# A selective-scan stage with tiles of two states by 512 steps in place of tiles of sixteen states by 64

**Profiler page.** One profiled execution on the slowest core, in us unless ns is written; L12 is line 12 of the kernel. 1 busy time (PEld: TensorE's weight loads), 2 busy tenths in 40 slices (PEclk: granted clock), 3 DMA queues, 4 the chain that ended last, 5 costly groups with the idle time before them and its releaser, 6 DMA issues. The chain is left out here.

```text
span 1128.1 us, 11486 instructions
## 1 busy us (share of the span) xinstructions
PE 1026.7 (91%) x3344; PEld 573.9 (51%) x3344; DVE 759.3 (67%) x987; ACT 733.6 (65%) x1424; POOL 661.7 (59%) x566
## 2 busy tenths in 40 slices
PE   7999999774998998998997997979998679999998
PEld 3458888521453453453453452634533434478886
DVE  5624444431789689689599898996896847245444
ACT  5568888576966655665665857756650035588886
POOL 0344444320879579678678797996789600644443
PEclk9999999985889589588598998995857969999999
DMA  6220211210112111111111111111111142102020
GB/s 192 76 76 1 85 46 49 96 58 0 57 38 75 38 50 63 39 57 56 40 57 56 58 57 57 63 68 39 57 56 63 49 151 75 53 24 85 1 94 10
DMA packets 28415, 66.66 MB, mean 59 GB/s; under 512 B 5344, under 2 KB 5600, under 8 KB 28096
## 3 DMA queue, kind: packets, MB, share of 16 engines
q1 hardware_dynamic: 28352, 65.92, 17.3%
HBM read 63.42 MB, written 2.49 MB: 58 GB/s over the span
## 5 line engine op out<-in xcount | busy, mean ns | idle before, releaser
L1290 DVE TENSOR_TENSOR_SCAN h<-decay,ps_m 128x1024 f32<-128x1024 f32 x128 | 292.6, 2286 | 15.0 <-PE ps_m L828 8.9
L828 PE MATMUL ps_m<-g,su 80*128 80x512 f32 x512 | 296.1, 715 | 1.4 <-POOL g L1095 1.1
L439 POOL TENSOR_TENSOR hidden_low_f<-hidden_f,hidden_high_f 128x512 fp32r<-128x512 f32 x96 | 123.9, 1291 | 164.0 <-ACT hidden_f L399 164.0
L995 ACT ACTIVATE decay<-delta,aneg 128x256 f32<-128x256 f32 x512 | 212.8, 494 | 4.3 <-DVE delta L1203 3.2
L1124 POOL TENSOR_TENSOR hc_for_vector<-h,cb 128x1024 f32<-128x1024 f32 x80 | 196.6, 2458 | 20.1 <-DVE u L1212 15.3
L828 PEld LDWEIGHTS ps_m<-g,su 80*128 80x128 f32 x512 | 108.1, 225 | 141.4 <-issue 132.3
L537 DVE TENSOR_TENSOR hidden_low_f<-ps_f,hidden_high_f 128x512 fp32r<-128x512 f32 x96 | 66.4, 691 | 141.2 <-ACT ps_f L396 141.2
L1095 POOL TENSOR_TENSOR g<-kern,bt 64x512 f32<-64x512 f32 x128 | 138.2, 1081 | 15.4 <-ACT bt L962 14.8
L1124 POOL TENSOR_TENSOR hc_for_pe<-h,cb 128x1024 f32<-128x1024 f32 x48 | 116.2, 2422 | 5.5
L1006 ACT ACTIVATE su<-ps_m 64x256 f32<-64x256 f32 x64 | 23.8, 372 | 134.9 <-PE ps_m L821 101.8
L1156 POOL TENSOR_TENSOR carry_in<-decay,h 128x16 f32<-128x16 f32 x112 | 33.7, 301 | 114.4 <-DVE h L1290 111.0
(11 more groups left out here) (147 smaller groups left out, 1706.2 us busy)
## 6 DMA issues: line engine op xcount, KB each, us to landing
cb<-c_scratch SPq DMA_DIRECT2D x64, 512.0 KB, 3.6
gates_spread_f<-g_scratch SPq DMA_DIRECT2D x64, 256.0 KB, 4.7
w_f<-in_w SPq DMA_DIRECT2D x32, 256.0 KB, 5.9
x_res<-in_x SPq DMA_DIRECT2D x4, 256.0 KB, 3.6
x_scratch<-x_res SPq DMA_DIRECT2D x4, 256.0 KB, 4.8
decay<-in_conv_w SPq DMA_DIRECT2D x1, 1024.0 KB, 7.0
decay<-x_scratch SPq DMA_DIRECT2D x1, 1024.0 KB, 6.9
out_x<-a SPq DMA_DIRECT2D x4, 256.0 KB, 5.0
```

The source lines that it names most:

```text
L439: pool.tensor_tensor(hl[:, q % RING, :], hf[:, q % RING, :], hh[:, q % RING, :].bitcast(F32), ALU.subtract)\
L828: mm = pe.matmul(ps[:, 2 * et + b, :], su[c % 2][:, et * 128:(et + 1) * 128], g[c % 2][:, b * NS // 2:(b + 1) * NS // 2, :], start=True, s ...
L995: act.activation(decay[:, half, et, :, n, :], delta[:, et, half * HL:(half + 1) * HL].rearrange("p (c t) -> p c t", t=CH), ACT.Exp, scale= ...
L1290: dve.tensor_tensor_scan(h[un % HR][:, :, :].rearrange("p n t -> p (n t)"), decay[:, half, et, ch, :, :].rearrange("p n t -> p (n t)"), ps ...
```

**Starting point.**

| what | before |
|---|---|
| time, median of 2 runs | 1122.22 us (1114.19 to 1130.26) |
| the profiled execution | 1129.9 us, its span 1128.1 us |
| scan stage (280 to 903 us), mean granted clock in stretches of 80 us | 0.79 to 0.96 |
| busy in that stage, 623 us | PE 569.93, DVE 526.03, POOL 488.58, ACT 369.93 us |
| DVE groups there | scans 128 x 2286 ns; reductions 80 x 1194 ns; 512-element sum with PSUM (L1231) 678 ns |
| longest wait of TensorE, 480 to 720 us | 6.6 us, L784 for the x of L1176 |
| longest wait of ScalarE, 300 to 850 us | 5.8 us, L1006 for the carry of L821 |

**Task.**

```python
for i in range(2):                                   # layers
    xz = rmsnorm(x, norm_w[i]) @ in_w.T              # 128 -> 2 x 256
    xb, z = split(xz)
    xb = silu(causal_conv4(xb) + conv_b)             # 256 channels
    dt, B, C = split(xb @ xp_w.T)                    # 8, 16 and 16 columns
    delta = softplus(dt @ dt_w.T + dt_b)
    dA = exp(delta[..., None] * -exp(a_log))         # step x 256 x 16 states
    mi = delta[..., None] * B[:, :, None, :] * xb[..., None]
    for t in range(512):
        v = 0.6 * v + mi[t]                          # first recurrence
        h = dA[t] * h + v                            # second recurrence
        y[t] = sum over states of h * C[t]
    x = x + ((y + dp * xb) * silu(z)) @ out_w.T
```

**Patch.** A tile is now 2 of the 16 states with all 512 steps of one group, eight tiles per group, still 16 per pass. Each state is one scan of 512 elements on VectorE, so nothing is carried between tiles: decay0, carry_in and the zeroed decays go. All eight chunks' inputs and carries are kept in `su`, and a tile's v is eight products of 128 columns (64 steps by 2 states) in place of two of 512. GpSimd makes `g` for all chunks by pairs of states. y is summed in a bank of PSUM per group: for the first 4 (group 0) or 2 (group 1) tiles by TensorE with the identity; for the other 10 of a pass GpSimd adds the tile's two states in SBUF and VectorE adds the sum to PSUM. A carry is read from a second copy of B, scaled by the last column of the kernel (`kl`). Inner x is made in the pass before the one ahead, the gate's first product too. Decays are 512 elements wide. PSUM banks and buffers are dealt out anew, and the lead-in is in another order.

```diff
+NP = NS // 2
 CBR = 3
-HR = 4
-PE_FROM = (0, 2)
-VECTOR_TILES = [k for k in range(UN) if k // ET >= HC or k // ET < PE_FROM[k % ET]]
+HR = 3
+HCR = 3
+PE_TILES = (4, 2)
...
+            v_bank = [ps[:, 2 * p:2 * p + 2, :].rearrange("p b f -> p (b f)").rearrange("p (t n) -> p t n", n=2) for p in range(2)]
+            chain = ps[:, 4, :]
+            y_bank = (ps[:, 5, :], ps[:, 6, :])
...
-            decay = sb("decay", [128, 2, ET, HC, NS, CH])
-            decay0 = sb("decay0", [128, 2, ET, HC, NS])
-            cb = sb("cb", [128, CBR, NS, CH])
-            g = [sb(f"g{p}", [CH + NS, NS, CH]) for p in range(2)]
-            su = [sb(f"su{p}", [CH + NS, EI]) for p in range(2)]
-            h = [sb(f"h{k}", [128, NS, CH]) for k in range(HR)]
-            hcp = [sb(f"hc_for_pe{et}", [128, HC - PE_FROM[et], NS, CH]) for et in range(ET)]
-            hcd = [sb(f"hc_for_vector{k}", [128, CH, NS]) for k in range(2)]
-            carry_in = sb("carry_in", [128, ET, NS])
+            decay = sb("decay", [128, ET, NS, L])
+            cb = sb("cb", [128, CBR, 2, L])
+            g = sb("g", [CH + NS, NP, NC, CH, 2])
+            su = sb("su", [CH + NS, NC, EI])
+            h = [sb(f"h{k}", [128, 2, L]) for k in range(HR)]
+            hc = [sb(f"hc{k}", [128, 2, L]) for k in range(HCR)]
...
+            def by_pe(t):
+                return t % NP < PE_TILES[(t // NP) % ET]
...
+                    def carry_product(q, c):
+                        i, et = q // ET, q % ET
                         if c == 0:
-                            pe.wait_ge(s_u, i * ET + ET)
+                            pe.wait_ge(s_suT, q * 2 + 2)
+                            pe.wait_ge(s_xpc, i * 4 + 4)
+                        else:
+                            pe.wait_ge(s_suc, q * (NC - 1) + c)
+                        pe.matmul(chain[0:NS, 0:128], kl[i % 2][:, c, :], su[:, c, et * 128:(et + 1) * 128], start=True, stop=True).then_inc(s_ca, 1)
+
+                    def v_product(t):
+                        i, q, j = t // UN, t // NP, t % NP
+                        et = q % ET
+                        pe.wait_ge(s_g, i * NP * 2 + j * 2 + 2)
+                        if t >= 2:
+                            pe.wait_ge(s_scan, t - 1)
+                        if j == 0:
+                            pe.wait_ge(s_suT, q * 2 + 2)
+                        for c in range(NC):
+                            if j == 0 and c:
+                                pe.wait_ge(s_suc, q * (NC - 1) + c)
+                            mm = pe.matmul(v_bank[t % 2][:, c * CH:(c + 1) * CH, :], su[:, c, et * 128:(et + 1) * 128],
+                                           g[:, j, c, :, :], start=True, stop=True)
+                        mm.then_inc(s_v, 1)
...
+                        for m in range(2):
+                            mm = pe.matmul(y_bank[et], ident[:, :], hc[t % HCR][:, m, :], start=(j == 0 and m == 0),
+                                           stop=(j == PE_TILES[et] - 1 and m == 1))
+                        mm.then_inc(s_yp, 1)
...
+                    carry_at = {2: (0, 1), 3: (1, 2), 4: (3, 4), 5: (4, 5), 6: (6, 7)}
+                    carry_ahead = {4: (2, 3), 6: (5, 6)}
+                    for t in range(TILES):
+                        i, k = t // UN, t % UN
+                        n, more, further = i + 1, i + 1 < PAIRS, i + 2 < PAIRS
+                        q, m = t // NP + (0 if k >= NP else 1), t % NP
+                        nextq = t // NP + 1
+                        chained = nextq < PAIRS * ET
+                        if chained and m in carry_ahead:
+                            for c in range(*carry_ahead[m]):
+                                carry_product(nextq, c)
+                        v_product(t)
+                        if chained and m < 2:
+                            transposes(nextq, m)
+                        if chained and m in carry_at:
+                            for c in range(*carry_at[m]):
+                                carry_product(nextq, c)
+                        if i == 0 and k == 0:
+                            inner_taps(1, 1, 2, 4)
+                            gate_product(1, 0)
+                        if more and k == 1:
+                            dt_c_product(n)
+                        if more and k == 3:
+                            dt_product(n, 0)
+                        if more and k == 4:
+                            b_products(n)
+                        if i and k == 5:
+                            out_product(i - 1)
+                        if further and k == 7:
+                            mean_square(i + 2)
+                        if more and k == 8:
+                            gate_product(n, 1)
+                        if further and k in (11, 12):
+                            inner_taps(i + 2, 0, 2 * (k - 11), 2 * (k - 11) + 2)
+                        if more and k == 12:
+                            dt_product(n, 1)
+                        if further and k in (13, 14):
+                            inner_taps(i + 2, 1, 2 * (k - 13), 2 * (k - 13) + 2)
+                        if further and k == 15:
+                            gate_product(i + 2, 0)
+                        if t >= 3 and by_pe(t - 3):
+                            sum_states(t - 3)
...
+                    def copy_carry(q, c):
+                        et = q % ET
+                        act.wait_ge(s_ca, q * (NC - 1) + c + 1)
+                        act.activation(su[CH:CH + NS, c + 1, et * 128:(et + 1) * 128], chain[0:NS, 0:128], ACT.Copy).then_inc(s_suc, 1)
...
+                    def kernel_half(i, half):
+                        j, b = half // 2, half % 2
+                        pool.wait_ge(s_xpc, i * 4 + 3)
+                        if i:
+                            pool.wait_ge(s_v, (i - 1) * UN + NP + j + 1)
+                        c = slice(b * NC // 2, (b + 1) * NC // 2)
+                        pool.tensor_tensor(g[:, j, c, :, :], kern[:, :].unsqueeze(1).unsqueeze(3).broadcast_to([CH + NS, NC // 2, CH, 2]),
+                                           bt[i % 2][:, c, 2 * j:2 * j + 2].unsqueeze(2).broadcast_to([CH + NS, NC // 2, CH, 2]), ALU.mult)\
+                            .then_inc(s_g, 1)
+
+                    def times_c(t):
+                        pool.wait_ge(s_cb[t % CBR], (t // CBR) * 16 + 16)
+                        pool.wait_ge(s_scan, t + 1)
+                        if t >= HCR:
+                            wait_summed(pool, t - HCR)
+                        pool.tensor_tensor(hc[t % HCR][:, :, :], h[t % HR][:, :, :], cb[:, t % CBR, :, :], ALU.mult).then_inc((s_hp, s_hc)[by_pe(t)], 1)
+                        if not by_pe(t):
+                            pool.wait_ge(s_hp, sum(not by_pe(m) for m in range(t + 1)))
+                            pool.tensor_tensor(hc[t % HCR][:, 0, :], hc[t % HCR][:, 0, :], hc[t % HCR][:, 1, :], ALU.add).then_inc(s_hc, 1)
...
+                    for half in range(NP * 2):
+                        kernel_half(0, half)
+
+                    ahead = {9: (0, 1), 10: (1, 2), 11: (2, 4), 12: (4, 5), 13: (5, 6), 14: (6, 8), 15: (8, 9)}
+                    rest = {0: (9, 10), 1: (10, 11), 2: (11, 12), 3: (12, 13), 4: (13, 14), 5: (14, 16)}
+                    for t in range(TILES):
+                        i, k = t // UN, t % UN
+                        times_c(t)
+                        if i and k in rest:
+                            for half in range(*rest[k]):
+                                kernel_half(i, half)
+                        if i + 1 < PAIRS and k in ahead:
+                            for half in range(*ahead[k]):
+                                kernel_half(i + 1, half)
...
+                    def add_tile(t):
+                        q, j = t // NP, t % NP
+                        et = q % ET
+                        turn = sum(not by_pe(m) for m in range(t))
+                        if j == PE_TILES[et]:
+                            dve.wait_ge(s_yp, sum(by_pe(m) for m in range(t)))
+                        dve.wait_ge(s_hc, t + 1)
+                        if turn:
+                            dve.wait_ge(s_y, turn)
+                        dve.tensor_tensor(y_bank[et], y_bank[et], hc[t % HCR][:, 0, :], ALU.add).then_inc(s_y, 1)
+
+                    def gated_output(q):
+                        i, et = q // ET, q % ET
+                        wait_summed(dve, q * NP + NP - 1)
+                        dve.scalar_tensor_tensor(y_bank[et], xb(i, et), wo(i, "dp", et), y_bank[et], ALU.mult, ALU.add).then_inc(s_yd, 1)
+                        dve.wait_ge(s_yd, q + 1)
...
+                        for m in range(2):
+                            scan = dve.tensor_tensor_scan(h[t % HR][:, m, :], decay[:, q % ET, 2 * j + m, :], v_bank[t % 2][:, :, m], 0.0,
+                                                          ALU.mult, ALU.add)
+                        scan.then_inc(s_scan, 1)
+
+                        if t >= 2 and not by_pe(t - 2):
```

(98 more changed lines are left out.)

706 lines of the change are left out of this document (264 added, 442 removed).

**Effect.** Slower: a run takes 6.0% more time than it did.

The changed kernel took 1189.28 us (median of 11 runs, 1185.13 to 1192.86) beside 1121.65 us for the kernel before (median of 10, 1114.19 to 1133.44): the ratio is 1.060, 95% interval 1.056 to 1.064. The profiled execution of it has a span of 1186.7 us. Nearly all of the difference lies in the scan stage. From its first scan to the next stage's first product it was about 280 to 912 us; it is now 280 to 973 us, 86 us per pass in place of 79.

A forecast was written before the change was run, and what follows sets the result against it. GpSimd was taken as the limit in the scan stage, near 71 us per pass: eight passes 568 against 623 us, 55 less, 3 given back. 1122 - 52 = 1070 us, 1038 to 1108 in 8 of 10 cases.

The forecast's parts named there:

- Idle time at the pass's start goes, and with it most of the half clock.: Scan stage, pass start: TensorE's wait of up to 6.6 us for inner x goes, and most of the 0.50 clock.
- GpSimd becomes the limit, near 71 us per pass.: Scan stage: GpSimd's products with C, kernel halves and additions take 68 us per pass, near 71 with waits.
- VectorE falls from 66 to about 60 us per pass.: Scan stage: VectorE loses reductions and carry additions, gets ten 512-element additions, and falls from 66 to about 60 us.
- TensorE's own work hardly grows, 1.95 us for a tile's v.: Scan stage: a tile's v takes sixteen 128-column instructions, about 1.95 us, against 1.98 us for four of 512.
- The rival that I named: Scan stage: TensorE-ScalarE carry round trips keep clock 0.50 half of each pass; kernel about 1160 us; over 2% slower 0.09.

**Why the prediction was wrong.**

The forecast was 1070 us, faster; the measured time is 1189.28 us, slower.

The main cause: in the scan stage VectorE and TensorE take turns, and in the changed kernel they overlap less: both are busy for 405 us of it, where it was 475. VectorE's scan needs v, its input, which TensorE makes for at most two tiles ahead. VectorE's idle time in the stage rose from 101 to 181 us while its work fell by 20, which gives the 60 us by which the stage grew. In 148 us of it, a scan starts within 0.35 us of the end of its v, and 18 us at TensorE's sums of states are new; the kernel before had 84 us of waiting for v. TensorE is at work in 174 of the 181 us, and it is not the half clock that grew: 57 us of them are at half clock, 71 before, but 117 at full clock, 27 before.

TensorE is late for two reasons. It stands for VectorE, 44 us for u (from which v is made) and 21 us for x, and in all 92 us where it was 33. And between two tiles' v it has the products for dt, B and the output, the sums and the carries to do: over 4 us in the middle of each pass, so that there, at full clock, one v comes 6.4 us after the other. v was held for two tiles in the kernel before as well. What is narrower now is the product of h with C: a sum by TensorE has to follow within three tiles, where each of the six summed tiles had a buffer of its own.

Four runs bear on this. With GpSimd's additions left out, 103 us of its work, the kernel took 1164.53 us, 25 less, and VectorE's busy time had fallen by 23, so GpSimd does not set the time. With 54 us of additions given to VectorE on top of that, it took 49 us more. With TensorE at a mean granted clock of 0.64 in place of 0.86 and the others' work nearly equal, it took 1308.85 us, 120 more. With two of TensorE's sums moved from the first group of a pass to the second, the idle time of VectorE moved with them (7.0 us per pass went to nothing in the first half, 6.3 were added at the tiles 12 to 14) and the kernel took 1200.54 us. How much each of the two reasons costs was not settled: moving the waits for u and x gave 11 us, in four runs that spread over 17.5, and no run held v or the products with C for more tiles.

Step by step:

- "Idle time at the pass's start goes, and with it most of the half clock." This is the step that failed first. The wait for inner x at the products for dt and C did go. But the second group's u is now made at the very end of a pass and TensorE transposes it at the very start of the next, so in the pass looked at it waits 6.55 us there, and 3.5 us for x before the second group's taps, which use the same PSUM bank. For u and x it waits 64 us, where 20 were for x before. The mean granted clock rose only from 0.82 to 0.86, not to near 1, and TensorE's time at half clock fell from 225 to 200 us. With the two waits moved later, TensorE stopped at the next product that needs x instead, and the kernel took 1178.39 us at a clock of 0.80. The Trainium skill, page "TensorE: Matmul & The Clock Gate", section "HAM oscillation — how this bites in real kernels", tells of a kernel that goes back to the half clock in every turn of its loop because TensorE waits for a transfer in each. The trace agrees, with v at 3.62 us after the 6.55 us of standing and 1.95 us before it. But idle time is not the only thing before a fall: with three sums per pass cut to 16 columns, the clock fell behind such a sum after only 0.28 us of idle time in the 15 us before.
- "GpSimd becomes the limit, near 71 us per pass." This step gave the 1070 us, and it failed. GpSimd's durations were close: 2351, 1397 and 1086 ns against the 2.40, 1.29 and 1.05 us that I took, 66 us busy per pass. But a pass takes 86 us, and GpSimd stands idle for 166 us of the stage. The step took the greatest sum of work as the time of a pass, which holds only if the engines can run ahead of each other far enough; here h and its product with C are held for three tiles and v for two.
- "VectorE falls from 66 to about 60 us per pass." It is 64 (511 / 8). The scans (1203 ns) and additions (674 ns) are as forecast; the operations whose inputs are both in SBUF are stretched beside GpSimd's: the addition for delta took 3.1 us on average in the stage and 0.69 in the lead-in, and with it left out the product behind it took 3.06 us in place of 1.64. The Trainium skill, page "SBUF — State Buffer", section "SBUF: two separate sides", says that VectorE and GpSimd share a pair of ports that one of them holds for a whole instruction, and names VectorE's operations with two SBUF inputs. The trace agrees: the 3.25 us addition ends only after GpSimd's 2.33 us product beside it, and the additions to PSUM keep their 0.67 us. In size it is a side cause: with three such operations left out the changed kernel gained 27 us, and the kernel before gained 17 by the same edit.
- "TensorE's own work hardly grows, 1.95 us for a tile's v." Right, 1.95 us at full clock. The weight loads alone take as long, as 16 moving columns took 1.96 us. The Trainium skill, page "TensorE: Matmul & The Clock Gate", section "LDWEIGHTS (loading the stationary operand)", gives the ns of a weight load as its columns / 1.2, which is 107 ns for 128. An estimate from that figure is 1.71 us for sixteen; the trace has 1.96 us for the whole group, with its tail.
- The rival that I named, the clock still at 0.50 for half of each pass and about 1160 us, had the direction, but for carries between TensorE and ScalarE. These cost TensorE only 2.5 us of waiting, and the clock was at half for 200 of 692 us and less than before; it was u, x and the order of work. Its sum was low too: 64 us of work with half of the time at half clock give 85 us per pass and not 82, which is about 1180 us. That this is near the measured time is luck, as the mean clock was 0.86 and not 0.75.

**What to carry to other kernels.**

The largest sum of work per turn is a lower bound for the turn, not its time: before trusting it, follow each engine's fixed order across the turn's border and ask for every product what the other engine has to finish first, and how many tiles of look-ahead the buffers allow. To find which engines set the pace, add or take away a known amount of work on each: here a microsecond added to VectorE came back as 0.9 (49 of 54 us) and one taken from GpSimd as 0.24 at most (25 of 103), at busy shares of 74 and 76%. Adding and taking away differ: of 63 us taken from VectorE 27 came back, as the other engine of the pair then lasted. And when a step's edit changes nothing in the total, look whether the idle time has moved. A saving in TensorE's columns can be given back by the clock, as with the shortened sums here (0.78 in place of 0.86, nothing gained), so the clock has to be read in every experiment.

**What the runs showed of the hardware that was not expected.**

- Eight float32 products with 80x128 weights (16 instructions) took 1.96 us with 16 moving columns and 1.95 us with 128, at full clock. With 128x64 weights and 16 moving columns, 32 instructions took 2.04 us.
- With the 16-column products, TensorE was busy 92% of the stage (744 of 813 us), more than with 128 columns (84%), and its mean granted clock was 0.64 in place of 0.86. With three sums per pass cut to 16 columns it was 0.78, and a group behind such a sum ran at half clock (3.25 us in place of 1.95) with 0.28 us of idle time of TensorE in the 15 us ahead of it.
- A stretched operation of VectorE is a wait that the profile counts as busy: with the operation left out, the next one with two SBUF inputs took it over (1.64 us became 3.06). So VectorE's busy time holds waiting for GpSimd.
